# Norm roots of the context keys moved from GpSimd to ScalarE and VectorE, with new order tables for every engine

## The chip, the core and the metric

The kernel runs on one core of one Trainium2 chip. Its five engines are TensorE (PE, with its weight loads shown as PEld), VectorE (DVE), ScalarE (ACT), GpSimd (POOL) and SyncE (SP, which issues the transfers). The metric is the device time of one execution in microseconds, as the median over several runs; lower is better.

## The reference, cut to what matters

Two model layers are applied to `x` (8 batches of 64 tokens, width 128). The first is a four-layer decoder with self and cross attention, a bilinear message block and a linear map. The second starts with a cross attention in which 64 latents per batch look at a context of 1601 keys plus the latents themselves; then come a self attention with 16 heads and eight experts. The change concerns the norm of the keys in that cross attention:

```python
def rmsnorm(x, gamma):
    n = jnp.linalg.norm(x, axis=-1, keepdims=True) * x.shape[-1] ** (-0.5)
    return x / jnp.maximum(n, RMS_EPS) * gamma
...
k, v = (kv[..., :INNER], kv[..., INNER:])
qn = rmsnorm(q, q_gamma) * SCALE
kn = rmsnorm(k, k_gamma)
sim = jnp.einsum('bhid,bhjd->bhij', qn, kn)
```

There are two heads of width 64, so each key needs two numbers 1/norm.

## The kernel before, in words

All work is cut into *pieces*: a name `p`, an index `i` (layer, batch, tile or expert) and an index `g` (tile of 128 tokens, or group of keys). 512 tokens make 4 tiles. Every engine has a queue of its pieces, written out by hand: the table `PLACES` gives each piece its place in the queue of its engine, `PLACED` gives each PE piece its bank of PSUM (8 banks), and `WARM` puts some matmuls on zeros (line 727) ahead of a few PE pieces. An engine works through its queue strictly in order; pieces on different engines meet through semaphores (`after` waits, `done` signals). A PE piece that takes a bank first waits until the piece that read the bank's last content is done (`take`).

The stages in order of time, with the names that matter below. **Layers** (0 to 3): `turn1`, `project`, `scores`, `weigh0`, `turn_o`, `out`, `qc`, `cscores`, `cweigh`, `cout`, `gate`, `down` and others on PE, with softmax and norm work between them on DVE, ACT and POOL. The four tiles are interleaved. **Messages** and the linear map: pieces `m_...` and `f_...`, one set per tile; their tanh (`m_tanh0`, `m_tanh1`) is on ACT. **Latents**: `l_turn` turns the normalized latents of a tile (line 1032). **Context**: for each of 8 batches, 13 blocks of 128 keys in four groups (4, 4, 4 and 1 blocks). A group goes through

- `c_normed` (POOL, lines 1733 and 1735) or `c_spread` (ACT): normalized context
- `c_turn` (PE, L1061), `c_turned` (ACT), `c_keys` (PE, L1067): keys
- `c_squares` (ACT, L1307) into `ksq`, `c_sums` (DVE, L1514) into `kss`: squared norms, 128x8
- `c_rnorm` (POOL, L1738 and L1739) into `rk`: a floor, then the power -0.5
- `c_scores` (PE, L1077 and L1079), `c_scaled` (DVE, L1518): scores times `rk`
- `c_top` (DVE): running maximum over the groups

Per batch, `top` (DVE, L1536 and L1538) joins the maxima, `top_turn` (PE, L1085), `top_row`, `top_diag` (DVE) and `top_spread` (PE, L1089) spread the row maximum; `shifted` (DVE, L1550), `weights` (ACT, exp, L1311), `sum_ctx` (PE, L1094), `u_turn` (L1102) and `heads` (PE, L1106 to L1112) with `h_recip` (DVE, L1561) end it. **Experts**: a self attention per tile (layer index 4), and for two pairs of tiles eight times `e_up` (PE, L1155), relu on both ACT (`e_relu0`, L1342) and DVE (`e_relu1`, L1617), `e_down` (PE, L1164), `e_add` (DVE, L1631). For a pair, `e_relu` of expert i waits for `e_down` of expert i-2, and `e_down` for `e_relu`.

The kernel holds a second program for other inputs (`GENERAL`); the runs here take the first one (`FAST`).

Of the kernel before, what the change touches and what calls it, by code (L numbers as in the profile page):

```python
# [2141 lines left out]
```

How the kernel before makes its waits and increments, by code:

```python
        def step(eng, name, instruction):  # L682
            instruction.then_inc(s[name], 1)
            steps[name] += 1
            eng.wait_ge(s[name], steps[name])
# [1 line left out]
        def after(eng, od, p, i, g=0):  # L688
            if i >= 0 and g >= 0:
                eng.wait_ge(s[SIGNAL.get(p, p)], od.count[p, i, g])
# [1 line left out]
        def after_all(eng, od, p, i):  # L693
            if i >= 0:
                eng.wait_ge(s[SIGNAL.get(p, p)], od.last(p, i))
# [18 lines left out]
        def take(pe, od, p, i, g):  # L714
            for users in od.bank[p, i, g][1]:
                for f, j, k in users:
                    pe.wait_ge(s[SIGNAL.get(f, f)], od.count[f, j, k])
            bank = held(od, p, i, g)
            if od is FAST:
                keep_warm(bank, WARM.get((p, i, g), 0))
            return bank
# [44 lines left out]
        def open_pool(pool):  # L767
            pool.wait_ge(s["par_set"], 1)
            pool.wait_ge(s["y_moments"], 1)
            nc.gpsimd.tensor_tensor(lg[:], mv[:, :, 1], par[:, 0:1].to_broadcast([P, T]), ALU.add).then_inc(s["y_power0"], 1)
            pool.wait_ge(s["y_power0"], 1)
            nc.gpsimd.tensor_tensor(rstd[:], lg[:], par[:, 1:2].to_broadcast([P, T]), ALU.pow).then_inc(s["y_power"], 1)
# [1 line left out]
        def open_dve(dve):  # L774
# [5 lines left out]
            nc.vector.memset(vblk[:], 0.0).then_inc(s["vector_step"], 1)  # L780
            steps["vector_step"] += 1
            dve.wait_ge(s["x_loaded"], 16)
            for t in range(T):
# [1221 lines left out]
        def either(eng, few, whole):  # L2005
            eng.wait_ge(s["flag_ready"], 1)
            met = dict(steps)
```

## Time and profile before

| | before |
|---|---|
| median of 3 runs | 488.76 us (488.09 to 489.97) |
| the profiled execution | 495.46 us |
| its span, first to last instruction | 493.5 us |
| PE busy | 455.0 us (92%) |
| DVE, ACT, POOL busy | 366.1, 280.3, 217.8 us |
| mean granted TensorE clock | 0.972 |

The profile is one execution; it lies 6.7 us above the median of the runs. Busy time is the time in which the engine ran instructions; a stall of PE is a time in which it has no matmul to run because another engine, a bank or a transfer is late. The granted clock is 1.00 at 2.4 GHz and 0.50 at 1.2 GHz.

### The profile page before, as it was taken

To read this page: it belongs to the slowest core of one execution; us is meant where nothing else is said; L and a number is where in the kernel's file an instruction comes from. 1 tells how busy PE (TensorE), PEld (TensorE's weight loads), DVE (VectorE), ACT (ScalarE), POOL (GpSimd) and SP (SyncE) were. 2 spreads that over 40 slices of the span, in tenths; PEclk is the share of its full clock that TensorE was granted. 3 is DMA by queue.
4 is the path that set the end of the run, shared out by engine and by line. 5 is a ranking of instruction groups with operands and counts; after the bars stand their busy time and mean duration, and the time that the engine had idled before them with its cause. 6 is when DMAs were issued, how large, how long until landed. Compare 5 with 4: busy or idle time off the path is not lost.

```text
span 493.5 us, 14858 instructions
## 1 busy us (share of the span) xinstructions
PE 455.0 (92%) x5683; PEld 392.6 (80%) x5705; DVE 366.1 (74%) x1053; ACT 280.3 (57%) x752; POOL 217.8 (44%) x350
## 2 busy tenths in 40 slices
PE   8998998999879989999789999978999899999997
PEld 3666876777769767889779899867889798789996
DVE  5888899669874897565752669978788996865553
ACT  3688487767766787662562544836657644443131
POOL 4703474534452475211652449966667751110000
PEclk9999799999988998999989999979999999999999
DMA  7921222030201400000420037030100000000000
GB/s 206 386 83 41 68 79 66 3 107 20 98 30 35 139 3 2 2 3 3 149 70 1 4 114 298 17 117 2 68 2 2 0 1 1 3 1 4 0 2 26
DMA packets 10321, 27.84 MB, mean 56 GB/s; under 512 B 1391, under 2 KB 5381, under 8 KB 9990
## 3 DMA queue, kind: packets, MB, share of 16 engines
q1 hardware_dynamic: 10246, 26.82, 16.1%
q8 instruction: 49, 0.80, 0.7%
q14 instruction: 26, 0.21, 0.1%
HBM read 26.55 MB, written 0.26 MB: 54 GB/s over the span
## 4 chain that ended last, share of the span: by engine, by line
PE 58%; DVE 20%; POOL 8%; ACT 6%; issue 6%; DMA 1%; SPq 0%; DVEq 0%; POOLq 0%; ACTq 0%
PE ps L1164 6%; PE ps L1155 6%; PE ps L1008 3%; PE ps L1094 3%; PE ps L939 3%; PE ps L879 3%; PE ps L1079 3%; PE ps L972 2%; POOL rk L1739 2%; PE ps L869 2%; PE ps L1067 2%; DVE mx L1381 2%; POOL rsx L1720 2%; PE ps L999 2%; DVE own L1386 2%
## 5 line engine op out<-in xcount | busy, mean ns | idle before, releaser
L1682 POOL TENSOR_TENSOR rstd<-ss,par 128x1 f32<-128x1 f32 x52 | 28.7, 557 | 60.0 <-ACT sq L1184 59.9
L1739 POOL TENSOR_TENSOR rk<-rk,par 128x8 f32<-128x8 f32 (+1 forms) x32 | 46.0, 1438 | 2.7
L1212 ACT ACTIVATE own<-own 128x512 f32<-128x512 f32 x56 | 35.2, 628 | 17.4 <-DVE own L1412 8.7
L1381 DVE TENSOR_REDUCE mx<-ps 128x8 f32<-128x512 f32 x40 | 27.3, 682 | 5.0 <-PE ps L861 4.7
L1079 PE MATMUL ps<-own,xnT 128*128 128x128 f32 x208 | 29.6, 282 | 0.9 <-DVE ssq L1486 0.3
L1164 PE MATMUL ps<-we,own 128*128 128x128 f32 x256 | 30.3, 276 | 0.0
L1672 POOL TENSOR_TENSOR qk<-own 128x128 f32<-128x128 f32 x40 | 18.6, 470 | 25.9 <-DVE own L1374 25.4
L1164 PEld LDWEIGHTS ps<-we,own 128*128 128x128 f32 x256 | 29.7, 192 | 0.4
L1155 PE MATMUL ps<-hT,we 128*128 128x256 f32 x128 | 29.7, 381 | 0.2 <-issue 0.2
L1079 PEld LDWEIGHTS ps<-own,xnT 128*128 128x128 f32 x208 | 28.5, 197 | 1.4 <-issue 0.5
L1342 ACT ACTIVATE own<-ps,we 128x256 f32<-128x256 f32 x32 | 13.4, 470 | 28.4 <-PE ps L1155 22.5
L1695 POOL TENSOR_TENSOR rstd<-mv,par 128x1 f32<-128x1 f32 x24 | 5.1, 213 | 54.0 <-DVE mv L1441 54.0
L1067 PE MATMUL ps<-xw,xnT 128*128 128x128 f32 x208 | 28.5, 280 | 0.1
L1386 DVE TENSOR_TENSOR own<-ps,mx 128x512 f32<-128x512 f32 x40 | 27.5, 688 | 1.2
L1094 PE MATMUL ps<-xh,own 128*128 128x130 f32 x208 | 26.7, 277 | 0.1
L1374 DVE SCALAR_TENSOR_TENSOR own<-ps,wa,trig 128x128 f32<-128x128 f32 x80 | 23.0, 343 | 4.8 <-PE ps L838 4.6
L1301 ACT ACTIVATE xnT<-ps,xw 128x512 f32<-128x512 f32 (+1 forms) x32 | 21.6, 696 | 8.4 <-PE ps L1061 5.2
L1067 PEld LDWEIGHTS ps<-xw,xnT 128*128 128x128 f32 x208 | 25.3, 191 | 1.2 <-ACT xnT L1301 0.3
L1155 PEld LDWEIGHTS ps<-hT,we 128*128 128x128 f32 x128 | 23.5, 191 | 3.2 <-issue 0.4
L869 PE MATMUL ps<-cf,own 128*128 128x128 f32 x160 | 24.2, 281 | 1.6 <-DVE rec L1561 1.0
L879 PEld LDWEIGHTS ps<-vblk,own 128*64 128x64 f32 x640 | 21.2, 137 | 5.4 <-issue 2.0
L1216 ACT COPY own<-ps 128x512 f32<-128x512 f32 x40 | 22.9, 582 | 4.6 <-PE ps L869 4.3
(247 smaller groups left out, 1309.0 us busy)
## 6 DMA issues: line engine op xcount, KB each, us to landing
cx<-ctx_in SPq DMA_DIRECT2D x14, 768.0 KB
we<-we_in SPq DMA_DIRECT2D x8, 514.0 KB, 6.8
wc<-wc_in SPq DMA_DIRECT2D x4, 768.5 KB, 6.0
wa<-wa_in SPq DMA_DIRECT2D x5, 387.0 KB, 3.0
uvT<-uvT_in SPq DMA_DIRECT2D x1, 1024.0 KB, 10.1
uv<-uv_in SPq DMA_DIRECT2D x1, 1024.0 KB, 10.5
wb<-wb_in SPq DMA_DIRECT2D x4, 128.5 KB, 4.2
wm<-wm_in SPq DMA_DIRECT2D x1, 512.0 KB, 6.0
```

What stands on the lines that cost most here:

```text
L869: last = nc.tensor.transpose(bank[:, P * j:P * j + P], pr[:, g, 512 * k + P * j:512 * k + P * j + P], ident)
L879: last = nc.tensor.matmul(bank[L * b:L * b + L, 18 * j:18 * j + 18], pts[:, g, P * j + L * b:P * j + L * b + L], vblk[:, g, b, j, :, :], s ...
L1067: last = nc.tensor.matmul(bank[:, P * j:P * j + P], xnT[n % 3][:, P * j:P * j + P], xw[:, X_K:X_K + P], start=True, stop=True)
L1079: last = nc.tensor.matmul(bank[:, P * j:P * j + P], xnT[n % 3][:, P * j:P * j + P], columns(qp[t][:, k, :, :]), start=False, stop=True, sk ...
L1094: last = nc.tensor.matmul(bank[:, 0:D + 2], sT[i][:, c, :], xh[i % 3][:, c, :], start=(c == 0), stop=(c == CT - 1))
L1155: last = nc.tensor.matmul(bank[:, 2 * P * c:2 * P * c + 2 * P], we[:, i, W_1 + P * c:W_1 + P * c + P], columns(hT[:, 2 * g:2 * g + 2, :]), ...
L1164: last = nc.tensor.matmul(bank[:, P * k:P * k + P], hid[g][i % 2][:, c, P * k:P * k + P], we[:, i, W_2 + P * c:W_2 + P * c + P], start=(c ...
L1212: done(nc.scalar.activation(pr[:, g, a:a + 512], sd[:, g, a:a + 512], ACT.Exp), p)
L1381: done(nc.vector.tensor_reduce(mx[:, g, 8 * k:8 * k + 8].rearrange("p (r i) -> p r i", i=4), quad(od, i, g)[:, 2 * k:2 * k + 2, :, :], AX, ...
L1386: done(nc.vector.tensor_tensor(sd[:, g, 512 * k:512 * k + 512].rearrange("p (r i k) -> p r i k", i=4, k=L), quad(od, i, g)[:, 2 * k:2 * k ...
L1682: done(nc.gpsimd.tensor_tensor(rstd[:, t:t + 1], ss[:, t:t + 1], par[:, 1:2], ALU.pow), p)
L1739: done(nc.gpsimd.tensor_tensor(rk[:, n, 0:2 * w], rk[:, n, 0:2 * w], par[:, 1:2].to_broadcast([P, 2 * w]), ALU.pow), p)
```

## The change

`c_rnorm` leaves the queue of POOL. Its floor becomes a second instruction of `c_sums` on DVE, in place on `kss`; its power becomes two instructions on ACT, a logarithm and an exponential with scale -0.5. Ahead of the first group of each batch, ACT loads the table set that holds both functions; a set is loaded eight times in a run, once for each batch. The program before loads one set, once, at its start. `c_scaled` now waits for ACT.

```diff
@@ act_context
+            elif p == "c_rnorm":
+                if leads(od, p, i, g):
+                    nc.scalar.preload_act_table_set("natural_log_exp_and_others")
+                after(act, od, "c_sums", i, g)
+                roots = rk[:, n, 0:2 * width(g)]
+                step(act, "scalar_step", nc.scalar.activation(roots, kss[:, n, 0:2 * width(g)], ACT.Ln))
+                done(nc.scalar.activation(roots, roots, ACT.Exp, scale=-0.5), p)
@@ dve_context
             elif p == "c_sums":
                 after(dve, od, "c_squares", i, g)
-                done(nc.vector.tensor_reduce(kss[:, n, 0:2 * w], ksq[n % 2][:, 0:P * w].rearrange("p (a d) -> p a d", d=XD), AX, ALU.add), p)
+                squares = kss[:, n, 0:2 * w]
+                step(dve, "vector_step", nc.vector.tensor_reduce(squares, ksq[n % 2][:, 0:P * w].rearrange("p (a d) -> p a d", d=XD), AX, ALU.add))
+                done(nc.vector.tensor_scalar(squares, squares, RMS_FLOOR, None, ALU.max), p)
@@ pool_piece
-            elif p == "c_rnorm":
-                after(pool, od, "c_sums", i, g)
-                step(pool, "pool_step", nc.gpsimd.tensor_scalar(rk[:, n, 0:2 * w], kss[:, n, 0:2 * w], RMS_FLOOR, None, ALU.max))
-                done(nc.gpsimd.tensor_tensor(rk[:, n, 0:2 * w], rk[:, n, 0:2 * w], par[:, 1:2].to_broadcast([P, 2 * w]), ALU.pow), p)
@@ PLACES (every row is new; one row here)
-    "top_turn": (449, 459, 481, 512, 549, 573, 590, 605),
+    "top_turn": (447, 469, 487, 504, 539, 570, 586, 606),
@@ WARM
-    ("turn1", 0, 0): 7, ("down", 0, 2): 3, ("turn3", 0, 3): 1, ("turn_1", 1, 2): 2, ("turn2", 1, 1): 1, ("turn1", 2, 0): 2,
-    ("out", 2, 0): 4, ("project_q", 3, 0): 1, ("turn_1", 3, 2): 2, ("turn3", 3, 0): 2, ("out", 3, 3): 2, ("c_turn", 7, 0): 2,
+    ("turn2", 0, 3): 2, ("turn1", 1, 1): 4, ("project_q", 1, 3): 3, ("turn0", 1, 1): 2, ("turn1", 2, 0): 2, ("turn0", 2, 0): 2,
+    ("out", 3, 0): 2, ("turn2", 3, 0): 1, ("cturn", 3, 1): 3, ("l_turn", 0, 0): 2,
```

All of `PLACES`, `PLACED` and `WARM` is new, so every engine runs its pieces in another order, in the layers too. The number of PE pieces stays 689; the matmuls on zeros in `WARM` go from 29 to 23. All tanh of the messages (`m_tanh`) stand ahead of the first `c_rnorm` on ACT.

How close dependent pieces stand can be counted in both orders. A PE piece is *tight* here if at most one other PE piece lies between it and the PE piece whose result it gets back through another engine. In the layers 54 of 332 such pieces were tight and 43 are now; with none between there were 2 and are now 8. After the layers 27 were tight and 13 are. On DVE, the median number of pieces between a group's `c_sums` and its `c_scaled` goes from 6.5 to 3; at most two lie between in 1 group of 32 before and in 14 now.

Three places on PE follow.

The first is where the latents of tile 0 are turned. In the messages stage, PE before ran, from the linear map of tile 0 (`f_mm`, L1020, which the latents need) to `l_turn` (L1032):

```order
L1020 MATMUL ps<-ffc,hT 128x128
L951 MATMUL ps<-wc,own 128x128 x4
L978 MATMUL ps<-cf,own 128x128 x8
L988 MATMUL ps<-own 64x64 x32
L965 MATMUL ps<-cf,h 128x128
L978 MATMUL ps<-cf,own 128x128 x8
L988 MATMUL ps<-own 64x64 x32
L972 MATMUL ps<-hT,uvT 128x128 x16
L1032 MATMUL ps<-cf,o 128x128
```

In the changed program the same `l_turn` stands later in the stage; these are the last rows ahead of it, and its `f_mm` lies ten rows ahead of the first of them:

```order
L999 MATMUL ps<-qh,own 64x64 x32
L944 MATMUL ps<-hT,wc 128x128 x4
L972 MATMUL ps<-hT,uvT 128x128 x8
L951 MATMUL ps<-wc,own 128x128 x4
L1008 MATMUL ps<-uv,own 128x128 x16
L988 MATMUL ps<-own 64x64 x64
L978 MATMUL ps<-cf,own 128x128 x8
L1014 MATMUL ps<-cf,h 128x128
L727 MATMUL ps<-still 128x512 x2
L1032 MATMUL ps<-cf,o 128x128
```

Between `f_mm` and `l_turn` of tile 0 there were 8 PE pieces and are now 18.

The second place is in the context stage, batch 2: PE before, from the scores of its last group (L1077 and L1079) to `top_spread` (L1089). The rows L1106 to L1112 come twice in a row, for `heads` of batches 0 and 1; the second set is shown.

```order
L1106 MATMUL ps<-rs,eye 64x4
L1111 MATMUL ps<-xw,utx 64x64
L1112 MATMUL ps<-qk,own 64x64
L1111 MATMUL ps<-xw,utx 64x64
L1112 MATMUL ps<-qk,own 64x64
L1067 MATMUL ps<-xw,xnT 128x128 x4
L1085 MATMUL ps<-cf,mxp 128x128
L1077 MATMUL ps<-sel,notm 128x512
L1079 MATMUL ps<-own,xnT 128x128 x4
L1118 MATMUL ps<-cf,ox 128x128
L1089 MATMUL ps<-dg,ones 128x128
```

And now, from the same scores of batch 2 (its last group of one block) to `top_turn` and on:

```order
L1077 MATMUL ps<-sel,notm 128x128
L1079 MATMUL ps<-own,xnT 128x128
L1102 MATMUL ps<-cf,un_x 128x128
L1061 MATMUL ps<-cf,xh 128x128 x4
L1094 MATMUL ps<-xh,own 128x130 x4
L1061 MATMUL ps<-cf,xh 128x128 x8
L1067 MATMUL ps<-xw,xnT 128x128 x12
L1085 MATMUL ps<-cf,mxp 128x128
L1061 MATMUL ps<-cf,xh 128x128
L1077 MATMUL ps<-sel,notm 128x512
L1079 MATMUL ps<-own,xnT 128x128 x4
```

Eight pieces of three batches now lie between the last scores of batch 2 and its `top_turn`, where three were (`heads` twice and one `c_keys`); `top_spread` follows 5 pieces behind `top_turn`, where it was 2. `top_turn` of batch 2 before took the bank that `heads` of batch 1 had used, and so waited for `h_recip` of batch 1; it now takes a bank that `c_squares` of batch 3 frees.

The third place is the end of PE's queue. Before (L1155 is `e_up`, L1164 `e_down`; 4 and 8 matmuls are one piece):

```order
L1147 MATMUL ps<-b,own 128x128 x2
L1164 MATMUL ps<-we,own 128x128 x8
L1155 MATMUL ps<-hT,we 128x256 x12
L1164 MATMUL ps<-we,own 128x128 x16
L1155 MATMUL ps<-hT,we 128x256 x8
L1164 MATMUL ps<-we,own 128x128 x32
L1155 MATMUL ps<-hT,we 128x256 x8
L1164 MATMUL ps<-we,own 128x128 x16
```

And now:

```order
L1141 MATMUL ps<-cf,chosen 8x128 x2
L1164 MATMUL ps<-we,own 128x128 x24
L1147 MATMUL ps<-b,own 128x128 x2
L1155 MATMUL ps<-hT,we 128x256 x16
L1164 MATMUL ps<-we,own 128x128 x32
L1155 MATMUL ps<-hT,we 128x256 x4
L1164 MATMUL ps<-we,own 128x128 x8
```

The last `e_up` and the last `e_down`, expert 7 of the second pair, now stand next to each other, with nothing between; before, `e_down` of expert 7 of the first pair lay between them.

## Rows read from the trace of the kernel before

**Rows 1.** Page, part 1, and part 4 (chain that ended last, by engine).

```profile
PE 455.0 (92%) x5683; PEld 392.6 (80%) x5705; DVE 366.1 (74%) x1053; ACT 280.3 (57%) x752; POOL 217.8 (44%) x350
...
PE 58%; DVE 20%; POOL 8%; ACT 6%; issue 6%; DMA 1%; SPq 0%; DVEq 0%; POOLq 0%; ACTq 0%
```

**Rows 2.** Windows by stage: stretch, length, busy time of each engine, granted clock.

```profile
0.00:207.00 207.00, 187.74 (x2505) 148.05 (x2514) 164.96 (x537) 143.43 (x444) 98.53 (x176) 0.96 0.25 81
207.00:259.00 52.00, 47.32 (x1079) 43.74 (x1079) 32.15 (x63) 26.24 (x54) 18.56 (x32) 0.97 0.17 53
...
285.00:326.00 41.00, 37.83 (x304) 34.20 (x305) 36.70 (x93) 23.82 (x53) 31.32 (x44) 0.98 0.41 154
326.00:352.00 26.00, 23.07 (x167) 20.94 (x170) 20.36 (x50) 16.17 (x39) 17.04 (x22) 0.89 0.13 50
352.00:423.00 71.00, 66.65 (x663) 60.16 (x667) 59.65 (x158) 38.63 (x92) 39.87 (x52) 1.00 0.01 2
423.00:493.50 70.50, 66.80 (x534) 61.20 (x533) 39.85 (x129) 21.75 (x55) 3.71 (x9) 1.00 0.02 6
```

**Rows 3.** Groups by line and shape on POOL: busy us, mean ns, idle before.

```profile
L1739 POOL TENSOR_TENSOR rk<-rk,par 128x8 f32<-128x8 f32 x24 | 40.1, 1672 | 2.0
...
L1738 POOL TENSOR_SCALAR rk<-kss 128x8 f32<-128x8 f32 x24 | 6.3, 261 | 19.9 <-DVE kss L1514 18.7
L1739 POOL TENSOR_TENSOR rk<-rk,par 128x2 f32<-128x2 f32 x8 | 5.9, 734 | 0.7
```

**Rows 4.** The line of the power (L1739): who waited for it (us, times).

```profile
  DVE own L1518: 1.6, 3
```

**Rows 5.** Timeline of POOL: two of 35 instructions, 293.65 to 323.44 us.

```profile
293.65 0.24 POOL L1738 TENSOR_SCALAR rk<-kss 128x8 f32<-128x8 f32 x1
...
314.16 1.05 POOL L1733 TENSOR_TENSOR xh<-cx,mvx 128x512 f32<-128x512 f32 x1
```

**Rows 6.** Timeline of PE, opening, messages, context: start, duration, [idle before, releaser].

```profile
7.61 1.68 PE L727 MATMUL ps<-still 128*128 128x512 bf16 x7 [0.22 <-issue]
...
246.42 0.45 PE L1032 MATMUL ps<-cf,o 128*128 128x128 f32 x1 [2.79 <-DVE o L1444]
...
325.71 0.45 PE L1085 MATMUL ps<-cf,mxp 128*128 128x128 f32 x1 [2.07 <-DVE rec L1561]
326.42 1.92 PE L1079 MATMUL ps<-own,xnT 128*128 128x128 f32 x8 [0.27 <-DVE ssq L1486]
...
332.00 1.05 PE L1079 MATMUL ps<-own,xnT 128*128 128x128 f32 x8
...
345.62 0.30 PE L1085 MATMUL ps<-cf,mxp 128*128 128x128 f32 x1 [1.32 <-DVE mxp L1538]
...
388.46 0.46 PE L1089 MATMUL ps<-dg,ones 128*128 128x128 f32 x2 [1.04 <-DVE dg L1545]
```

**Rows 7.** Windows around stalls of PE, and that of POOL's queue in rows 5.

```profile
140.00:144.00 4.00, 2.36 (x83) 1.44 (x84) 2.60 (x5) 2.02 (x7) 3.75 (x6) 0.97 0.00 0
144.00:151.00 7.00, 7.00 (x46) 6.60 (x46) 3.10 (x6) 3.84 (x9) 1.36 (x3) 0.53 0.01 2
246.50:250.00 3.50, 3.50 (x77) 3.17 (x81) 1.51 (x2) 1.47 (x2) 3.42 (x4) 0.56 0.39 82
...
293.65:323.44 29.79, 28.74 (x229) 26.13 (x229) 27.93 (x62) 19.41 (x45) 27.73 (x35) 1.00 0.48 185
...
325.00:332.00 7.00, 6.02 (x29) 5.59 (x30) 4.83 (x16) 2.18 (x5) 4.75 (x8) 0.54 0.27 104
```

**Rows 8.** Groups by line and shape on ACT and DVE: nearest to the new instructions.

```profile
L2030 ACT ACT_TABLE_LOAD x1 | 1.3, 1283 | 0.7 <-PEq L2134 0.7
...
L1332 ACT ACTIVATE gex<-gsh 128x16 f32<-128x16 f32 x2 | 0.4, 216 | 1.8 <-DVE gsh L1591 1.7
...
L1600 DVE TENSOR_TENSOR rank<-prob,best 128x16 f32<-128x16 f32 x4 | 0.7, 175 | 0.1
```

**Rows 9.** Timeline of all engines, the end of the program.

```profile
486.61 0.84 ACT L1342 ACTIVATE own<-ps,we 128x256 f32<-128x256 f32 x2 [0.89 <-PE ps L1155]
```

More of the change, by code:

```diff
@@ new lines @@
+    "m_pairs1": (351, 388, 375, 406),
+    "m_sums0": (356, 412, 383, 417),
+    "m_sums1": (360, 400, 381, 413),
+    "m_back": (362, 415, 387, 421),
+    "f_turn": (368, 422, 391, 427),
+    "f_mm": (373, 424, 393, 430),
+    "l_turn": (392, 440, 408, 443),
+    "l_qkv": (397, 444, 434, 446),
+    "q_turn": (401, 462, 450, 461),
+    "qk0": (404, 466, 457, 465),
+    "qk1": (405, 470, 454, 464),
+    "l_scores": (407, 472, 467, 468),
+    "bwv_p": (395,),
+    "c_turn": (396, 414, 419, 420, 429, 431, 432, 433, 448, 449, 451, 459, 480, 482, 483, 488, 505, 506, 509, 510, 526, 528, 529, 546, 547, 548, 551,
+        553, 574, 579, 580, 581),
@@ L401 @@
-    "m_sums1": "2202",
-    "m_back": "2764",
-    "f_turn": "5367",
-    "f_mm": "5325",
-    "l_turn": "0664",
-    "l_qkv": "6656",
-    "q_turn": "2526",
-    "qk0": "3526",
-    "qk1": "2770",
-    "l_scores": "6572",
-    "bwv_p": "5",
-    "c_turn": "73420140536242550543645147010145",
-    "c_keys": "72426120412745400045651563010120",
-    "c_scores": "76353210502236342676462532214540",
-    "top_turn": "41760512",
-    "top_spread": "36763312",
-    "sum_ctx": "47174050",
-    "u_turn": "37174352",
@@ new lines @@
+    "turn_1": "02102030450540561571",
+    "weigh0": "10023221566706666770",
+    "turn_o": "11323234566706661370",
+    "out": "11323235546757673311",
+    "turn2": "3203101616464773",
+    "qc": "3003201546464767",
+    "cscores": "4444404000000000",
+    "cturn": "3201241677747574",
+    "cweigh": "3203241677777574",
+    "cturn_o": "3203044677617575",
+    "cout": "3505364170604246",
+    "turn3": "1445347461434670",
+    "gate": "2064204440264424",
+    "down": "2062507475244524",
+    "m_turn": "6474",
@@ new lines @@
+    "m_across0": "0662",
+    "m_across1": "4604",
+    "m_along0": "2626",
+    "m_along1": "6220",
+    "m_pairs0": "4446",
+    "m_pairs1": "4604",
+    "m_sums0": "6022",
+    "m_sums1": "6606",
+    "m_back": "6057",
+    "f_turn": "4666",
+    "f_mm": "5566",
+    "l_turn": "7272",
+    "l_qkv": "1032",
+    "q_turn": "0036",
+    "qk0": "0044",
+    "qk1": "1076",
+    "l_scores": "6474",
+    "bwv_p": "5",
+    "c_turn": "03065012415105054510512567514640",
+    "c_keys": "01465011413745073532121247414637",
@@ L428 @@
+    "c_scores": "21745051646776452113240467575603",
+    "top_turn": "56460702",
+    "top_spread": "60660712",
+    "sum_ctx": "51706202",
+    "u_turn": "56706103",
+    "heads": "43706105",
+    "o_turn": "0035",
+    "o_project": "4120",
+    "e_turn": "1106",
+    "e_logits": "16",
+    "e_cho": "41",
+    "e_b2": "13",
+    "e_up": "0462264062446624",
+    "e_down": "4061527362435674",
 }
 WARM = {
-    ("turn1", 0, 0): 7, ("down", 0, 2): 3, ("turn3", 0, 3): 1, ("turn_1", 1, 2): 2, ("turn2", 1, 1): 1, ("turn1", 2, 0): 2,
```

406 lines of the change are left out of this document (180 added, 226 removed), and 50 rows, old and new, of the table PLACES.

## The prediction

> **What bounds the kernel now.** I read the engines' busy time first [rows 1]: PE is busy for 455.0 of 493.5 us, so only the remaining 38.5 us, and what PE loses at the lower clock, can be won by moving or removing work on other engines. The chain that ended last agrees: PE holds 58% of it, DVE 20%, POOL 8%. Then I split the span by stage [rows 2]. PE is idle for 19.3 us in the layers (207 less 187.74), 4.7 in the messages (207 to 259), 3.2 + 2.9 in the middle of the context stage (285 to 352), 4.4 in the rest of it (352 to 423) and 3.7 in the experts. In the stretch 285 to 326 three engines are close to full: PE 37.83, DVE 36.70 and POOL 31.32 of 41 us. ACT has room (23.82). That is the only stretch in which POOL matters much.
>
> The lower clock is the second loss. The mean of 0.972 (the windows show in which stages it falls [rows 2]) means 0.028 x 493.5 / 0.5 = 27.6 us at 1.2 GHz. Its price is seen on equal groups: eight matmuls of line 1079 took 1.92 us at 326.42 and 1.05 us at 332.00 [rows 6], so the work is 1.83 times as long. In the 7 us from 325 with a mean clock of 0.54, PE was busy for 6.02 us [rows 7]; it lost about 6.02 x (1 - 1/1.83) = 2.7 us there. Over all the 27.6 us at that rate it is some 10 us. The three such stretches that I show each begin at or right behind a stall of PE: 2.36 of 4 us busy before 144, 2.79 us idle before 246.42, 2.07 us idle before 325.71 [rows 6, 7].
>
> **The change part by part.** *What leaves POOL.* 24 powers and floors of 128x8 are 40.1 + 6.3 us and 8 powers of 128x2 are 5.9 [rows 3]; with 8 small floors at about the same 0.26 us that is 54 us. Almost nobody waits for them directly: DVE's wait on that line is 1.6 us in 3 places [rows 4]. But POOL works through 35 instructions without a break from 293.65 to 323.44 us (27.73 of 29.79 us busy) [rows 5, 7], and the roots of batches 1 and 2 in it hold back the normalizing of batches 3 and 4, which begins only at 314.16 [rows 5]. Two batches of roots are 2 x (3 x 1.93 + 0.73 + 0.26) = 13.6 us of that queue; without them the normalizing may begin up to that much earlier. What PE lacks right behind this stretch is work of batch 3.
>
> *What comes to ACT.* The nearest row is an exponential of 128x16, 216 ns [rows 8]: 64 x 0.216 = 13.8 us at most for Ln and Exp, plus a wait between the two that no row shows (between nothing and another 0.2 us, 0 to 6 us in all). Eight loads at 1283 ns, the row of the one load at the start [rows 8], are 10.3 us; seven of them reload a set that is already there, and I take them at full price. So ACT gets about 24 us more between 259 and 423, where it is busy for about half of the time [rows 2]; it has the room, as a sum. On the way of one group the root takes 0.26 + 1.67 us on POOL and would take 0.17 on DVE and 0.43 on ACT, plus one more hop: about 1.2 us less, except in the first group of a batch, where the load of 1.28 us takes it back unless ACT comes to it early (it stands ahead of the wait for `c_sums`, so it can run while DVE still sums).
>
> The Trainium skill speaks against these loads: "ScalarE: Activation LUTs", section "What ACT_TABLE_LOAD costs", gives about 1.28 us for a load and as much again for a drain, 2.66 us for every switch to a different set. The load in this trace agrees on the first part with 1283 ns [rows 8]; the drain no row here shows. By that page eight loads would cost 21.3 us instead of 10.3, as an estimate.
>
> *What comes to DVE.* 32 floors; the nearest row is 175 ns for 128x16 [rows 8], so 5.6 us, between nothing (hidden in a wait for ACT) and twice that with the wait between sum and floor. DVE's room in 285 to 326 is 4.3 us, and about half of the floors fall there (2.5 us or so). I charge 1.0 us to the path for DVE and 1.0 us for the loads of the first batches.
>
> *Three stalls.* (a) `l_turn` of tile 0 waited 2.79 us for DVE [rows 6], and the clock behind it fell to 0.56 for 3.5 us [rows 7], worth 3.5 x 0.45 = 1.6 us. Now 18 pieces instead of 8 lie between it and the `f_mm` that it follows from, so I take this stall as closed; half of the clock's loss is given back: -2.8 - 0.8, of which I keep -3.0, as other chains of that stage get less cover. (b) `top_turn` and `top_spread` in the context stage waited 2.07 + 1.32 + 1.04 us [rows 6]. In batch 2 the wait of 2.07 us ended with `h_recip` of batch 1, which holds the bank; both the bank and the cover are other ones now, and over the stages behind the layers tight pieces fall from 27 to 13. I take 3.5 of these 4.4 us as won, another 1.0 from the smaller stalls of 285 to 423 (10.5 us in all [rows 2]), and 1.0 of the 2.7 us lost to the clock: -5.5. (c) At the end, `e_down` of the last expert must wait for its relu: the two engines took 0.84 us for it, and 0.89 us had passed before [rows 9] in which PE ran the next piece. PE now stands idle for about 0.84 + 0.25 for two hops: +1.1.
>
> *Warm-up matmuls.* Six fewer; they fill stalls, so I count nothing; seven of them took 1.68 us [rows 6], so if PE did not wait there anyway it would be 6 x 0.24 = 1.4 us less. *The layers.* All order there is new. 43 tight pieces instead of 54 speak for fewer stalls, 8 instead of 2 with nothing between speak against. I take 0, with -6 to +8 as bounds: a third of their 19.3 us of stalls won, or eight new stalls of half a us to one us each.
>
> The sum: -3.0 - 5.5 + 1.1 + 1.0 + 1.0 + 0 = -5.4 us, made against the profiled execution: 495.46 becomes about 490.1. That execution lies 6.7 us above the median of the runs; taken off the median, 488.76 becomes 483.4, and I say 483.5.
>
> **The rivals.** *The layers get worse.* Where a piece follows its producer with nothing between, PE waits for the whole detour. The price of such a detour is between 0.5 and 1 us, eight times: +4 to +8; worse, PE's clock fell to a mean of 0.53 for 7 us behind the sparse 4 us before 144 [rows 7], and each such drop costs about 2.7 us. Two more of these drops and +6 of stalls are +11.4, against -5.4: 494.8 us. It decides once the layers lose more than 5.4 us. For it: six more such places, and fewer warm-up matmuls. Against it: 11 fewer tight places in all. This ends on the slow side; 0.17.
>
> *The roots take the place of POOL.* ACT and DVE work strictly in order, and 14 groups have at most two DVE pieces between sum and use, where it was 1. If DVE waits there for ACT, 14 times up to 0.6 us, and the loads stand in the way of `c_turned` in the batches behind the first two, 6 x 1.28 us, up to 16 us of delay is about; PE covers most of it, as it is seldom tight there. If a third reaches PE, -5.4 becomes 0 and the time is 488.8. For it: DVE is nearly full in 285 to 326. Against: ACT has room. 0.15. By the skill's page the loads would bring another 6 x 1.38 us to this case, some 3 us more by the same third: 491.6 as an estimate.
>
> *Nothing but the place of the waits changes.* Hardly anybody waited for the roots [rows 4], so their move gives nothing; the new order closes some stalls and opens others of the same size: 488.8, within 2.4. 0.10.
>
> *The layers get better as well.* Tight places fall there as they do behind, and a third of 19.3 us is won and one or two drops of the clock: -5.4 - 6 - 3 = 474.5. 0.13.
>
> **How the numbers follow.** My own case holds 0.45: 483.5, with its own range from 479 to 488. 0.5% of the median is 2.4 us, about what this kernel's runs can tell (their spread is 1.9 us); the bounds are 486.3 and 491.2. Faster gets 0.34 of my own case's 0.45, the 0.13 of the last rival and 0.12 from the other three (0.03, 0.06, 0.03); that is 0.59. Slower gets 0.14 of the first rival and 0.04 of the second: 0.18. The rest, 0.23, is the same. The range must reach to both sides: 474 leaves out about 0.08 below and 493 about 0.11 above.
>
> **What would show each step.** Right: POOL's busy time falls by 54 us, ACT's grows by 20 to 30, DVE's by 5 to 7; eight loads of 1.28 us; `l_turn` of tile 0 and `top_turn` of batch 2 without a stall; PE idle for about 1 us ahead of the last `e_down`; PE's idle time at about 33 us. Wrong: PE's idle time grows in the first 207 us, or there are more stretches at 1.2 GHz than the five or so that 27.6 us make; DVE waits for ACT at `c_scaled` by many us; or ACT's loads last well over 1.28 us. Most likely wrong is the term for the layers, since no row bounds it closely.

## The result, and the profile after

The changed kernel takes **498.08 us** (median of 4 runs, 497.58 to 499.01); the kernel before took 489.37 us beside it. The ratio is 1.012 (95% interval 1.007 to 1.017): slower by 1.2%, outside the forecast's range of 474 to 493 us and on its wrong side. A second measurement of both gave 1.010 (1.006 to 1.015), 497.64 against 492.8 us. Medians are over all runs of a kernel; ratios leave out its slow runs, those more than 1.5% above its fastest.

| | before, profiled | after, profiled |
|---|---|---|
| this execution, its span | 495.46, 493.5 us | 497.81, 496.0 us |
| PE idle: to the first `m_turn` | 19.1 us | 23.2 us |
| PE idle: from there to the last `f_mm` | 5.3 us | 2.5 us |
| PE idle: from there to the end | 14.2 us | 17.0 us |
| mean granted clock | 0.972 | 0.978 |

Page of the kernel after, parts 1 and 4, against [rows 1]:

```profile
PE 453.3 (91%) x5678; PEld 390.0 (79%) x5699; DVE 359.4 (72%) x1085; ACT 300.8 (61%) x824; POOL 163.6 (33%) x286
...
PE 64%; DVE 15%; ACT 11%; issue 4%; POOL 3%; DMA 1%; SPq 0%; POOLq 0%; ACTq 0%; DVEq 0%
```

POOL lost the 54 us that were foreseen and ACT got 20.5. But PE's idle time grew, from 38.5 to 42.7 us, where 33 was forecast. ACT's share of the chain went from 6% to 11%. DVE's busy time, which was to grow by 5 to 7 us, fell by 6.7: the floors added 6.1, so its other instructions took 12.8 us less. Why they did was not followed.

Windows by stage of the kernel after (columns as in [rows 2]; the borders are its first `m_turn`, its last `f_mm`, and round numbers):

```profile
0.00:204.00 204.00, 180.81 (x2496) 141.11 (x2505) 158.39 (x535) 141.68 (x434) 96.90 (x174) 0.98 0.25 83
204.00:287.00 83.00, 80.51 (x1578) 75.53 (x1583) 48.56 (x109) 43.09 (x91) 24.80 (x48) 1.00 0.11 34
287.00:330.00 43.00, 40.48 (x318) 36.26 (x320) 38.73 (x109) 34.43 (x88) 13.50 (x22) 1.00 0.38 138
330.00:350.00 20.00, 15.93 (x100) 14.59 (x101) 12.68 (x32) 10.35 (x24) 7.35 (x7) 0.74 0.26 83
350.00:420.00 70.00, 64.51 (x605) 58.67 (x610) 57.95 (x162) 47.55 (x126) 15.10 (x22) 0.98 0.01 2
420.00:496.00 76.00, 71.03 (x591) 63.81 (x589) 43.03 (x144) 23.68 (x64) 5.95 (x14) 0.99 0.02 6
```

Read it by stage. The messages became better (2.5 us idle, clock 1.00). The 20 us from 330 are the bad ones: 4.07 us idle, and a clock of 0.74.

What stands there, in the timelines of PE, DVE and POOL of the kernel after (start, duration, [idle before, releaser]):

```profile
336.82 0.30 PE L1085 MATMUL ps<-cf,mxp 128*128 128x128 f32 x1 [3.73 <-DVE mxp L1547]
...
333.13 0.26 DVE L1527 TENSOR_TENSOR own<-ps,rk 128x128 f32<-128x128 f32 x1
...
333.51 0.84 DVE L1541 TENSOR_TENSOR sm<-own 128x128 f32<-128x128 f32 x1
...
334.49 1.13 DVE L1545 TENSOR_TENSOR mxp<-mxr 128x128 f32<-128x128 f32 x1
335.65 1.02 DVE L1547 TENSOR_TENSOR mxp<-mxp,sm 128x128 f32<-128x128 f32 x1
...
333.17 1.04 POOL L1742 TENSOR_TENSOR xh<-cx,mvx 128x512 f32<-128x512 f32 x1
334.29 1.18 POOL L1744 TENSOR_TENSOR xh<-xh,rsx 128x512 f32<-128x512 f32 x1
335.44 1.09 POOL L1742 TENSOR_TENSOR xh<-cx,mvx 128x512 f32<-128x512 f32 x1
```

`top_turn` of batch 3 waits 3.73 us for DVE. DVE's three last steps for it take 0.84, 1.13 and 1.02 us; the same lines took 0.28, 0.28 and 0.29 us for batch 2 (319.14 to 319.95). POOL normalizes context (`c_normed` of batch 5) all through them. Behind the stall PE ran at a granted clock of 0.52 for 10.2 us (in a second profile, `after_again` below, the same stall was followed by a clock of 0.72 and 0.71 in 336 to 339 and 339 to 342 us, which is about 3.4 us at the lower level):

```profile
10.70:17.50 6.80, 6.57 (x21) 4.75 (x22) 2.52 (x7) 2.68 (x11) 3.99 (x11) 0.52 0.98 334
...
338.50:348.70 10.20, 9.87 (x52) 8.83 (x52) 4.64 (x14) 5.17 (x10) 0.00 (x0) 0.52 0.24 81
```

The first of these two windows is the start, which is new as well. POOL and PE of the kernel after, opening:

```profile
8.73 1.04 POOL L1657 COPY mem<-memT 128x1024 f32<-128x1024 f32 x1 [2.38 <-DMA memT<-memT_in]
9.72 1.59 POOL L1691 TENSOR_TENSOR rstd<-ss,par 128x1 f32<-128x1 f32 x3
...
10.86 0.96 PE L827 MATMUL ps<-cf,h 128*128 128x128 f32 x2 [3.61 <-ACT h L1187]
```

In POOL's new order `mem_copy` stands ahead of the first `pow1` and waits for a transfer, so the first root of the layers' norm, ACT's `h` and PE's first `turn1` are late (10.86 us, before 9.70). The seven matmuls on zeros of [rows 6] are gone from the gap too, and the clock falls behind it.

Last, the new instructions on ACT and DVE, groups by line and shape (busy us, mean ns, idle before):

```profile
L1310 ACT ACT_TABLE_LOAD x8 | 10.3, 1283 | 0.1
...
L1314 ACT ACTIVATE rk<-rk 128x8 f32<-128x8 f32 x24 | 5.0, 209 | 0.8
L1313 ACT ACTIVATE rk<-kss 128x8 f32<-128x8 f32 x24 | 5.0, 208 | 4.2 <-DVE kss L1523 3.9
...
L1527 DVE TENSOR_TENSOR own<-ps,rk 128x512 f32<-128x512 f32 x24 | 16.4, 686 | 5.9 <-ACT rk L1314 4.2 <-PE ps L1079 1.6
...
L1523 DVE TENSOR_SCALAR kss<-kss 128x8 f32<-128x8 f32 x24 | 4.1, 172 | 0.8
```

Every price of a single instruction is as forecast. DVE's wait for the roots is 4.2 us in 5 places; it was 1.6 in 3 [rows 4].

### The profile page after: what moved, and what is told of

Read it like the earlier page. It is cut to its first block, busy times and chain, and to the rows that moved or that the text cites. A ratio compares the mean times of both kernels' runs of the same rounds, so it can differ in the third digit from the quotient of the medians.

```text
span 496.0 us, 14880 instructions
## 1 busy us (share of the span) xinstructions
PE 453.3 (91%) x5678; PEld 390.0 (79%) x5699; DVE 359.4 (72%) x1085; ACT 300.8 (61%) x824; POOL 163.6 (33%) x286
## 4 chain that ended last, share of the span: by engine, by line
PE 64%; DVE 15%; ACT 11%; issue 4%; POOL 3%; DMA 1%; SPq 0%; POOLq 0%; ACTq 0%; DVEq 0%
PE ps L1164 6%; PE ps L1155 6%; PE ps L1094 4%; PE ps L879 3%; PE ps L869 3%; PE ps L1079 3%; PE ps L1067 3%; PE ps L939 2%; PE ps L1008 2%; PE ps L972 2%; DVE stx L1514 2%; PE ps L944 2%; PE ps L951 2%; PE ps L832 2%; PE ps L1061 2%
## 5 line engine op out<-in xcount | busy, mean ns | idle before, releaser
L1742 POOL TENSOR_TENSOR xh<-cx,mvx 128x512 f32<-128x512 f32 x16 | 17.5, 1091 | 50.4 <-PE ps L1096 50.2
L1388 DVE TENSOR_REDUCE mx<-ps 128x8 f32<-128x512 f32 x40 | 25.8, 684 | 8.2 <-PE ps L861 8.1
L1164 PE MATMUL ps<-we,own 128*128 128x128 f32 x256 | 30.5, 276 | 1.2 <-DVE own L1626 1.2
L1164 PEld LDWEIGHTS ps<-we,own 128*128 128x128 f32 x256 | 29.6, 192 | 1.9 <-ACT own L1349 1.6
L1067 PE MATMUL ps<-xw,xnT 128*128 128x128 f32 x208 | 30.0, 293 | 1.2 <-ACT xnT L1301 1.1
L1079 PE MATMUL ps<-own,xnT 128*128 128x128 f32 x208 | 29.5, 282 | 1.2 <-issue 0.5
L1155 PE MATMUL ps<-hT,we 128*128 128x256 f32 x128 | 29.9, 383 | 0.0
L1079 PEld LDWEIGHTS ps<-own,xnT 128*128 128x128 f32 x208 | 28.5, 197 | 1.2 <-issue 0.2
L1067 PEld LDWEIGHTS ps<-xw,xnT 128*128 128x128 f32 x208 | 27.3, 206 | 2.7 <-issue 1.1
L1381 DVE SCALAR_TENSOR_TENSOR own<-ps,wa,trig 128x128 f32<-128x128 f32 x80 | 23.2, 343 | 6.8 <-PE ps L838 3.5
L1184 ACT ACTIVATE sq<-y 128x129 f32<-128x129 f32 x52 | 15.8, 304 | 19.4 <-DVE y L1425 12.3
L1094 PEld LDWEIGHTS ps<-xh,own 128*128 128x128 f32 x208 | 24.7, 191 | 2.4 <-ACT own L1318 0.9
L1393 DVE TENSOR_TENSOR own<-ps,mx 128x512 f32<-128x512 f32 x40 | 26.0, 682 | 0.0
L1155 PEld LDWEIGHTS ps<-hT,we 128*128 128x128 f32 x128 | 23.5, 190 | 3.1
L879 PE MATMUL ps<-vblk,own 128*64 128x18 f32 x640 | 23.8, 213 | 1.6 <-ACT own L1216 1.2
```

The source lines that it names most:

```text
L879: last = nc.tensor.matmul(bank[L * b:L * b + L, 18 * j:18 * j + 18], pts[:, g, P * j + L * b:P * j + L * b + L], vblk[:, g, b, j, :, :], s ...
L1067: last = nc.tensor.matmul(bank[:, P * j:P * j + P], xnT[n % 3][:, P * j:P * j + P], xw[:, X_K:X_K + P], start=True, stop=True)
L1079: last = nc.tensor.matmul(bank[:, P * j:P * j + P], xnT[n % 3][:, P * j:P * j + P], columns(qp[t][:, k, :, :]), start=False, stop=True, sk ...
L1094: last = nc.tensor.matmul(bank[:, 0:D + 2], sT[i][:, c, :], xh[i % 3][:, c, :], start=(c == 0), stop=(c == CT - 1))
L1155: last = nc.tensor.matmul(bank[:, 2 * P * c:2 * P * c + 2 * P], we[:, i, W_1 + P * c:W_1 + P * c + P], columns(hT[:, 2 * g:2 * g + 2, :]), ...
L1164: last = nc.tensor.matmul(bank[:, P * k:P * k + P], hid[g][i % 2][:, c, P * k:P * k + P], we[:, i, W_2 + P * c:W_2 + P * c + P], start=(c ...
```

## The experiments

Times are medians; ratios are to the kernel before, run beside each. For the place of a gain or loss I use three marks of a profile: the first `m_turn`, the last `f_mm`, and the end of the span. "The rest" is the time from the last `f_mm` to the end: the context and the experts.

**1. The start.** `start` moves one piece on POOL, behind the first three `pow1`:

```diff
-    "mem_copy": (0,),
+    "mem_copy": (3.5,),
```

> The changed kernel with the copy of the memory tokens (mem_copy) put behind the first three pow1 in GpSimd's queue, so that the norm's power no longer waits for the DMA of memT (2.38 us idle, then 1.04 us of copy). Nothing else moves. If the late start is part of the loss: the first turn1 on TensorE at about 9.3 to 9.9 us in place of 10.86, every later stage earlier by 1.0 to 1.5 us, more (up to 3 us) if the clock stays high, so 494.5 to 497 us. Rival: the layers have slack and take it up again, the first m_turn stays near 204 us and the time at 498.

497.94 us, ratio 1.011 (1.007 to 1.016): nothing won. `turn1` came at 9.38 us, 1.5 earlier, but the first `m_turn` stood at 204.2 as before the edit. In its profile the clock fell again at 10 to 15 us, and once more at about 123 us, where the changed kernel's had held; there the lead was gone. `start_warm` adds the matmuls:

```diff
 WARM = {
+    ("turn1", 0, 0): 7,
```

> The kernel start with the seven matmuls on the zero tile put back ahead of the first turn1, as the kernel before had them (1.68 us there). If the missing warm matmuls are what let TensorE's clock fall for 6.83 us at 10.7 to 17.5 us: granted clock of the first 20 us from 0.83 back to about 1.0 and some 3 us less than start, about 492 to 494 us. If the clock falls for another reason, the same as start within 0.5 us.

495.81 us, 1.008 (1.004 to 1.011): 2.1 us less than `start`, where 3 were expected. The clock of the first 20 us is 1.00 (0.83 after), the first `m_turn` is at 201.0 us, 3.2 us earlier. `warm` has the seven matmuls without the move of `mem_copy`:

> The changed kernel with only the seven matmuls on the zero tile put back ahead of the first turn1 (1.68 us of TensorE inside a stall of 3.5 us); the copy of the memory tokens stays ahead of the powers. If the clock after the first turn1 hangs on them alone: no fall of the clock at 10 to 17 us, first m_turn at 201 to 202.5 us, 494.5 to 496.5 us. If the late power is what costs: first turn1 still near 10.4 us, the clock falls all the same, within 0.7 us of the changed kernel (497.6 us).

496.02 us, 1.007 (1.004 to 1.010); `turn1` still late at 10.44 us, no fall of the clock there, first `m_turn` at 202.4. So the matmuls carry it, some 2 us by medians. The late power has no price that these runs resolve (495.81 beside 496.02 us).

**2. The two halves of the change.** `new_order_pool` keeps the new order and puts the roots back on POOL as powers; `old_order_act` keeps the old order and makes the edit of the code alone.

> The changed kernel's order with the roots back on GpSimd as powers (no floors on VectorE, no extra table loads, no Ln and Exp in the context); each power stands in GpSimd's queue where its sum of squares is ready. Theory A, the new order is what costs: the time stays with the changed kernel, 495 to 500 us. Rival B, the roots on ScalarE and the floors on VectorE cost the time (8 table loads, 10.3 us, and 6.1 us of floors): about 489 to 491 us.

516.25 us, 1.046 (1.039 to 1.053). Neither theory named this. Line of `c_scaled`, kernel `new_order_pool`, what it waited for (us, times):

```profile
  POOL rk L1739: 20.9, 18
```

The new order calls for the roots at once, and on POOL a root takes 1.9 us. In 8 of these places POOL stood idle until the sum came and began at once, as in this row of its timeline, and DVE waited for the floor and the power themselves; in most of the others POOL came from the root of another group or from another power, and from `c_normed` in one.

```profile
358.83 0.24 POOL L1738 TENSOR_SCALAR rk<-kss 128x8 f32<-128x8 f32 x1 [8.81 <-DVE kss L1513]
```

> The kernel before with the edit of the code alone: roots as Ln and Exp on ScalarE, floors on VectorE, each root in ScalarE's queue where its sum of squares is ready and none ahead of the last tanh; every other place as before. Theory A, the new order is what costs: 487 to 490 us, the stall of 2.79 us at the first l_turn gone or not. Rival B, the edit costs by itself: 494 us or more, with waits of VectorE for the root (c_scaled) above the 1.6 us of before or of the table loads on the chain.

504.32 us, 1.021 (1.012 to 1.029): theory B by its time, though not by the wait it named, since DVE waited at `c_scaled` for PE alone. The rest grew to 212.6 us; in a second profile of before it is 203.7 (below). So each half alone is worse than both together; "the order" and "the edit" can't be costed apart by these two runs.

**3. The three prices of the edit, one at a time, in the changed kernel.** `one_load`:

```diff
-                if leads(od, p, i, g):
+                if (i, leads(od, p, i, g)) == (0, True):
                     nc.scalar.preload_act_table_set("natural_log_exp_and_others")
```

> The changed kernel with one table load ahead of the first root of batch 0 in place of one for each batch (1 in place of 8, 1283 ns each; the set loaded is the same one). If ScalarE's queue is on the context's path: up to 9.0 us of ScalarE less and 1 to 4 us of the whole, ScalarE's table loads gone from the chain. Rival, what is seen of ScalarE in the context (it waits for TensorE and VectorE between its pieces): the loads fall into its idle time, within 1 us of the changed kernel, 497 to 499 us.

492.70 us (12 runs from 488.1 to 500.6; the eight that the ratio rests on have a median of 490.45), 0.996 (0.992 to 1.000). Its `top_turn` of batch 3 still waited 3.73 us. `late_normed` adds a wait to POOL:

```diff
             elif p == "c_normed":
...
+                if od is FAST and i == 5:
+                    after(pool, od, "top", 3)
```

> The changed kernel with one more wait in GpSimd's queue: c_normed of batch 5 starts after the step top of batch 3 on VectorE (about 335 us in place of 333.2 us). If GpSimd's c_normed is what stretches VectorE's steps on two operands in SBUF: the sm, mxp, mxp steps of batch 3 back from 0.84, 1.13 and 1.02 us to about 0.28 each, the stall ahead of the fourth top_turn from 3.73 to about 1.6 us, and where TensorE's clock then holds another 5 us: 490 to 496 us. Rival, VectorE is late there for its waits on TensorE and ScalarE, and the long durations are waits inside an instruction: the same three steps stay near 1 us and the time within 0.5 us of the changed kernel.

493.39 us, 1.003 (1.000 to 1.006). The same three DVE steps and the same `top_turn` in the kernel `late_normed`, and POOL's next piece:

```profile
334.49 0.27 DVE L1541 TENSOR_TENSOR sm<-own 128x128 f32<-128x128 f32 x1
...
334.89 0.27 DVE L1545 TENSOR_TENSOR mxp<-mxr 128x128 f32<-128x128 f32 x1
335.20 0.29 DVE L1547 TENSOR_TENSOR mxp<-mxp,sm 128x128 f32<-128x128 f32 x1
...
335.63 0.30 PE L1085 MATMUL ps<-cf,mxp 128*128 128x128 f32 x1 [1.58 <-DVE mxp L1547]
...
335.62 1.05 POOL L1744 TENSOR_TENSOR xh<-cx,mvx 128x512 f32<-128x512 f32 x1 [1.54 <-DVE mxp L1547]
```

With POOL quiet they take 0.27 to 0.29 us, the stall is 1.58 us, as expected to the tenth, and the clock held behind it. The rival, that a long duration hides a wait on PE or ACT, is out: nothing of those two was moved. `no_floors` drops the second step of `c_sums`:

```diff
-                step(dve, "vector_step", nc.vector.tensor_reduce(squares, ksq[n % 2][:, 0:P * w].rearrange("p (a d) -> p a d", d=XD), AX, ALU.add))
-                done(nc.vector.tensor_scalar(squares, squares, RMS_FLOOR, None, ALU.max), p)
+                done(nc.vector.tensor_reduce(squares, ksq[n % 2][:, 0:P * w].rearrange("p (a d) -> p a d", d=XD), AX, ALU.add), p)
```

> The changed kernel without the floors on VectorE: the sums of squares go to the logarithm as they are, so a sum below the floor would not be raised (left out: the maximum with the floor). 6.1 us of VectorE and 32 waits of VectorE for itself are gone. If the floors are on the path of the context: 1 to 4 us less, 494 to 497 us. If they fall into VectorE's idle time: within 0.7 us of the changed kernel.

494.36 us, 1.004 (1.001 to 1.008). A part of this gain is the collision's: with DVE earlier, one of its three steps escaped `c_normed` (0.28 us), the stall fell to 2.82 us, and the clock held behind it. Timeline of PE and DVE, kernel `no_floors`:

```profile
337.18 0.30 PE L1085 MATMUL ps<-cf,mxp 128*128 128x128 f32 x1 [2.82 <-DVE mxp L1546]
...
335.71 0.28 DVE L1544 TENSOR_TENSOR mxp<-mxr 128x128 f32<-128x128 f32 x1
```

These three ran in another session than the changed kernel had. So both kernels were taken again:

> The changed kernel again, beside the next three, since the runs that changed one thing in it were timed in other sessions. If its stalls are its own and not of one session: a stall of 3 to 4 us ahead of the fourth top_turn, a first turn1 near 10.9 us, 495 to 499 us. If one_load, late_normed and no_floors owe their 492 to 494 us to the session, it is at 492 to 494 us as well.

497.64 us, 1.010 (1.006 to 1.015); the `top_turn` of batch 3 again waited 3.73 us, `turn1` came at 10.36. The kernel before took 492.8 us here and 492.9 us beside those three, so the session was not it. By medians the loads cost 4.9, the collision 4.3 and the floors 3.3 us; by the ratios 7.1, 3.7 and 3.0, each uncertain by some 3 us.

What the loads do is seen at the `c_scaled` line: what DVE waited for there, first in `after_again`, then in `one_load`.

```profile
  ACT rk L1314: 4.8, 5
  PE ps L1079: 1.6, 1
```

```profile
  PE ps L1079: 1.8, 1
  ACT rk L1314: 1.0, 2
```

In the changed kernel all five places are the first group of a batch, where the load stands. The longest, ACT and DVE of `after_again`:

```profile
393.56 1.28 ACT L1310 ACT_TABLE_LOAD   x1
394.85 0.21 ACT L1313 ACTIVATE rk<-kss 128x8 f32<-128x8 f32 x1
...
392.63 0.28 DVE L1541 TENSOR_TENSOR sm<-own 128x128 f32<-128x128 f32 x1
395.33 0.69 DVE L1527 TENSOR_TENSOR own<-ps,rk 128x512 f32<-128x512 f32 x1 [2.42 <-ACT rk L1314]
```

The sum was ready at 392.12. ACT came to the load only behind another piece and then held the root for 1.28 us more; in `one_load` DVE waited 0.18 us in this place.

> The kernel before again, for a profile of an execution nearer to its median. If the profile that the forecast was read from was a late one (495.46 us beside 488.8 us of the other runs): a span near 488 to 491 us, less than the 27.6 us at the lower clock, the first m_turn at about 202 us in place of 206.50, the context (first m_turn to the end) again near 287 us. Rival: the gap lies in the context, which is then nearer to 282 us.

492.46 us (ratio to the other runs of before 1.000, 0.997 to 1.003); the profiled execution has a span of 490.1 us, the first `m_turn` at 201.3, the last `f_mm` at 286.4, the rest 203.7 us. So the execution that the forecast was read from was late in its layers, by 5.2 of 206.5 us, and its context was normal.

**4. Together.** `combined` is `start_warm`, `one_load` and `late_normed` in one; `combined_bias` also takes the floors off DVE:

```diff
-                step(act, "scalar_step", nc.scalar.activation(roots, kss[:, n, 0:2 * width(g)], ACT.Ln))
+                step(act, "scalar_step", nc.scalar.activation(roots, kss[:, n, 0:2 * width(g)], ACT.Ln, bias=par[:, 3:4]))
...
-                done(nc.vector.tensor_scalar(squares, squares, RMS_FLOOR, None, ALU.max), p)
```

> start_warm, one_load and late_normed together: the norm's power ahead of the copy of the memory tokens, seven matmuls on the zero tile ahead of the first turn1, one table load, c_normed of batch 5 after top of batch 3. If the start and the collision are the two losses: 2 us (start_warm) and 2 to 7 us (collision) below the changed kernel, 488 to 494 us, level with the kernel before or under it. If the collision is not a cause: as start_warm, 495 to 497 us.

484.30 us, 0.983 (0.978 to 0.988): below the range that was expected, in which the loads had no price.

> combined with the floors taken from VectorE: the floor is added to the sum as the logarithm's bias on ScalarE in place of a maximum on VectorE (root of the sum plus 1e-16, not of the larger of the two). If the floors are on the context's path as no_floors lets suppose: 1 to 4 us below combined, 480.5 to 483.5 us. If the two collisions were all: as combined within 0.7 us.

**481.34 us, 0.976 (0.972 to 0.981)**: faster than both kernels. Page of `combined_bias`, part 1, and PE's `top_turn` of batch 3:

```profile
PE 449.2 (94%) x5706; PEld 386.5 (80%) x5706; DVE 351.4 (73%) x1054; ACT 294.4 (61%) x817; POOL 163.8 (34%) x286
...
330.26 0.30 PE L1087 MATMUL ps<-cf,mxp 128*128 128x128 f32 x1 [1.20 <-DVE mxp L1548]
```

PE's idle time is 480.3 - 449.2 = 31.1 us. `late_start` takes only the mended start out of it:

> combined_bias (481.3 us) with the start as the changed kernel has it: the copy of the memory tokens ahead of the first powers, no matmuls on the zero tile ahead of the first turn1. If the late and cold start costs what start_warm gave back (2.1 us by medians, 3.2 us by the first m_turn of the two profiles): 483.5 to 485 us, the first m_turn at 204 to 205 us. If the layers take it up when the context is quick: 481 to 482 us.

483.91 us, 0.984 (0.980 to 0.987): the start is worth 2.6 us here as well. The other three together give 497.64 - 483.91 = 13.7 us, and one at a time they gave 4.9 + 4.3 + 3.3 = 12.5 (by the ratios 13.3, and 7.1 + 3.7 + 3.0 = 13.8). Within the uncertainty they add up, as separate causes would. Two are also seen apart: the stall of 3.73 us stayed in `one_load`, and the floors gave 3.0 us in `combined_bias` against `combined`, where the collision was gone already.

**5. The edit in the old order, without its prices.** `old_order_one` is `old_order_act` with one load, `old_order_bias` that with the floors as bias.

> old_order_act (the edit in the order of before, 504.3 us) with one table load in place of eight. If the seven loads that load the same set again are what the edit costs in the context: 5 us or more below old_order_act, 490 to 499 us. If the roots' wait in ScalarE's queue behind its other pieces costs it: within 2 us of old_order_act, 502 to 505 us.

498.86 us, 1.011 (1.007 to 1.015): 5.5 us less than with eight loads by medians, 4.8 by the ratios, so about their price in the new order.

> old_order_one (498.9 us) with the floors as the logarithm's bias on ScalarE in place of VectorE, so the edit in the order of before with neither of its two prices. If loads and floors are all that the edit costs there: level with the kernel before, 491 to 494 us. If the old order, laid out for roots on GpSimd, is itself a cost for roots in ScalarE's queue: 496 us or more.

496.86 us, 1.010 (1.006 to 1.013): still slower than before. From the first `m_turn` to the last `f_mm` its profile has 87.1 us (before 85.1), in the rest 205.3 (203.7). The cheap roots alone gain nothing in an order laid out for POOL; what `combined_bias` gains needs the new order. Which waits make up these 4 us was not followed further.

## Why the prediction was wrong, step by step

Marks of the profiles (us):

| | first `m_turn` | to the last `f_mm` | the rest | span |
|---|---|---|---|---|
| before, read for the forecast | 206.5 | 84.0 | 203.0 | 493.5 |
| before, again | 201.3 | 85.1 | 203.7 | 490.1 |
| after | 204.2 | 82.8 | 209.0 | 496.0 |
| after, again | 205.0 | 82.8 | 206.3 | 494.1 |
| `combined_bias` | 203.0 | 82.5 | 194.8 | 480.3 |

*The stall of `l_turn`, -3.0: right.* No stall is left there (252.90 us), and PE's idle time of the stretch fell by 2.8 us. The stretch itself is 1.2 us shorter than in the profile that the forecast was read from and 2.3 us shorter than in the second.

*Context stalls, -5.5: the step that failed.* Of the three waits of 4.4 us I took 3.5 as won. The 2.07 us in batch 2 went, but the 1.32 us ahead of `top_turn` of batch 3 became 3.73 and the 1.04 us ahead of `top_spread` of batch 5 became 1.50: 5.2 us in all. I counted the stalls of before as won without asking what would be late next in the new order. By `late_normed`, 2.15 of the 3.73 us are DVE's collision with `c_normed`; the other 1.58 remain without it.

The step rested on a wrong reading. I had the roots hold back the normalizing of batches 3 and 4, so that `c_normed` could begin up to 13.6 us earlier, and counted that as a gain alone. But `c_normed` of batch 3 also waits for `sum_ctx` of batch 0, whose tile it overwrites, and in the kernel before the last of its matmuls of line 1094 ended at 313.32 us, 0.84 us before `c_normed` began. In the changed kernel POOL stood idle for PE ahead of batches 3 and 4. Timelines, PE before and POOL after:

```profile
311.14 2.18 PE L1094 MATMUL ps<-xh,own 128*128 128x130 f32 x18
...
310.44 1.04 POOL L1742 TENSOR_TENSOR xh<-cx,mvx 128x512 f32<-128x512 f32 x1 [9.24 <-PE ps L1096]
...
328.50 1.07 POOL L1742 TENSOR_TENSOR xh<-cx,mvx 128x512 f32<-128x512 f32 x1 [13.76 <-PE ps L1096]
```

So batch 3 began 3.7 us earlier, batch 4 9.7 us later, and batch 5 (333.17 us, before 342.85) 9.7 us earlier, where it fell onto DVE's last steps for `top_turn` of batch 3.

That DVE and POOL collide, the Trainium skill states ("SBUF — State Buffer", section "Who interferes with whom"): a DVE instruction with two inputs in SBUF contends with a GpSimd instruction that reads SBUF. The trace agrees: 0.84 to 1.13 us against 0.28, while a step with one input in PSUM (L1527 at 333.13) kept its 0.26 us beside the same POOL work. It could have been read from before. Timeline of DVE and POOL, kernel before (line 1529 is the same step of `c_top` each time, 1557 `totals`, 1532 `c_top` of the last group, 1538 the last step of `top`, 1739 the power, 1733 `c_normed`):

```profile
298.72 0.42 DVE L1529 TENSOR_TENSOR mxr<-mxr,own 128x256 f32<-128x256 f32 x1
...
316.78 1.15 DVE L1529 TENSOR_TENSOR mxr<-mxr,own 128x256 f32<-128x256 f32 x1
...
320.21 0.99 DVE L1557 TENSOR_TENSOR rs<-un_x,cf 128x4 f32<-128x4 f32 x1
...
321.44 0.90 DVE L1532 TENSOR_TENSOR sm<-own 128x128 f32<-128x128 f32 x1
...
322.58 1.01 DVE L1538 TENSOR_TENSOR mxp<-mxp,sm 128x128 f32<-128x128 f32 x1
...
297.60 1.66 POOL L1739 TENSOR_TENSOR rk<-rk,par 128x8 f32<-128x8 f32 x1
...
316.35 1.29 POOL L1733 TENSOR_TENSOR xh<-cx,mvx 128x512 f32<-128x512 f32 x1
```

Beside the power the step took 0.42 us, beside `c_normed` 1.15, and the power stretched none of the steps of lines 1529, 1532 and 1538 that ran beside it (0.28 to 0.43 us). So the roots that left POOL had not disturbed DVE, and what stayed there does. The collision was not new either: in the kernel before it lay on the same steps of batch 2 (0.90 and 1.01 us) and of batch 3 (0.82 and 1.01 us at 343.40 and 344.46). In batch 2 it stood right ahead of the `h_recip` that I named for the stall of 2.07 us, so that stall may have been in part the same thing; no run separates the two.

*Loads of the first batches, +1.0: mechanism seen, size wrong.* Their duration was right, 1283 ns. I charged only the first two batches, on the thought that ACT reaches a load while DVE still sums. ACT works in order behind other pieces: in the changed kernel's profile the seven loads behind the first began between 0.7 us before and 0.8 us behind the first sum of their batch, and all ended 0.6 to 2.1 us behind it. So the batches behind pay too: 4.9 us by medians, 7.1 by the ratios. "ACT has room" was true of its busy time and says nothing on this. The drain that the Trainium skill gives with a switch of sets ("ScalarE: Activation LUTs", "What ACT_TABLE_LOAD costs") no row shows. Only the first of the eight loads is such a switch; it began 0.02 us behind the activation ahead of it, and the logarithm began 0.02 us behind its end. The estimate of 21.3 us put that drain on seven loads that switch nothing; there the logarithm began 0.01 to 0.02 us behind the load's end.

*DVE floors, +1.0: too small.* Their busy time is 6.1 us (5.6 estimated). 3.3 us of the time by `no_floors`, 3.0 by `combined_bias` against `combined`. About half of it reaches the end; DVE is what PE waits for in the context's longest stalls (3.73 and 1.50 us).

*The tail, +1.1: right.* PE waited 1.19 us ahead of the last `e_down`: 0.88 us for the relu on DVE, the rest for the two hops.

*Warm-up matmuls, 0: wrong, and with it the layers.* I took 0 with bounds of -6 to +8; against the second profile of before the layers ended 2.9 to 3.7 us later. The start is 1.8 to 2.6 us of that by medians (`start_warm` against the changed kernel, `combined_bias` against `late_start`). Single profiles do not settle the rest: `start_warm` has its first `m_turn` at 201.0 us, but `combined` and `combined_bias`, with the same start, at 203.1 and 203.0, and the kernel before itself at 206.5 and 201.3. I priced the seven matmuls by PE's time and not by what they do to the clock behind them, and did not compare POOL's first rows in the two orders, where `mem_copy` had gone ahead of `pow1`. The tight places in the layers, which I feared, cost nothing that can be seen in `start_warm`.

*Which rival.* Two came together: the layers got worse, though by the clock at the start and not by tight places, and the roots on ACT and DVE took the place of POOL, with DVE waiting for ACT at `c_scaled` behind the loads as that rival said (loads and floors cost 8.2 us by the medians of the single runs, 10.1 by the ratios; it had 5.4 beyond the 2.0 already charged). The collision of POOL and DVE was in none of the cases. Without the repeated loads, the floors on DVE, the collision and the late start, `combined_bias` is 11.4 us under the kernel before. So the change held a gain larger than the forecast's, and these four, of which I had charged 2 us, took more than it gave.

## What to carry to other kernels

A piece that is freed to start earlier needs a look at everything it waits for, and at what will then run beside it: here PE's `sum_ctx`, and not the roots, held `c_normed` of batch 3 back by all but 0.84 us, and where it did come earlier it fell onto DVE's shortest chain and made its steps three to four times as long. Load an activation table once where the set does not change, and judge an in-order engine by what stands ahead of a piece, not by its free time. A lead of one us or so should be traced to the end of the span before it is counted: 1.5 us won at the start were lost again at 123 us in `start`, and were kept in `start_warm`, which has matmuls on zeros in the gap ahead.

## What had not been expected of the hardware

A load of the table set that is already active took the full 1283 ns, seven times of seven. A DVE instruction with one tensor in SBUF and a scalar per partition was stretched too: `top_diag` took 1.06 us beside `c_normed` of batch 7, where it took 0.29 us at 322.07 (in the kernel before 0.68 us at 387.64, also beside `c_normed`). It ends a stall that `combined_bias` still has (1.63 us there). Timeline of DVE, POOL and PE, kernel after:

```profile
387.48 1.06 DVE L1554 TENSOR_SCALAR dg<-cf,mx 128x128 f32<-128x128 f32 x1
...
387.24 1.22 POOL L1742 TENSOR_TENSOR xh<-cx,mvx 128x512 f32<-128x512 f32 x1
...
388.69 0.46 PE L1089 MATMUL ps<-dg,ones 128*128 128x128 f32 x2 [1.50 <-DVE dg L1554]
```

Why the clock fell at 123 us in `start` and not in `start_warm` stays open: no stall of PE over 0.7 us stands in the 13 us ahead of it. It fell there in `no_floors` and `late_start` too, which keep the start of the changed kernel.
